# Two load streams of an eight-core layer kernel are issued from ScalarE's queue in place of SyncE's

## The chip, the cores and the metric

The kernel runs on all eight cores of one Trainium2 chip. Each core computes 2048 of the 16384 tokens with the same program; the cores exchange nothing. The metric is device microseconds of the slowest core. Matmul operands are bf16, inputs and the output are float32 in DRAM.

## What is computed

The reference, cut to what matters. Both weight matrices are 4096 x 4096; the mask is an int32 matrix of the same size, reduced to 32 x 32 blocks that are kept or dropped whole.

```python
xn = layernorm(x)                                   # over 4096 features
block = mask.reshape(128, 32, 128, 32).sum((1, 3)) > 0
s = einsum('bsk,nk->bsn', xn, weight * repeat(block))
y = einsum('bth,oh->bto', xn, W_base) + b_base
z = einsum('bth,erh->bter', xn, lora_A[active])     # 4 active experts, rank 8
alpha = softmax(log(prior[active]) + xn @ router_W.T [active] + router_b[active])
y += einsum('bteo,bte->bto', einsum('bter,eor->bteo', z, lora_B[active]) * 2, alpha)
out = x + s * silu(y)
```

## The kernel before

Features lie on partitions and tokens on the free axis, so x is read and the output written transposed. A core works through its 2048 tokens in two passes of 1024 (`TP`), p = 0 and 1. Each pass has three stages.

**Start stage** (`plan_ln`). For each of 32 feature chunks, x (128 x 1024) is loaded to one of two `xbuf`; ScalarE casts it to bf16 in `xn` (L521) and squares it (L525), and TensorE sums both over the features (L531, L540). In pass 0 the stage also reduces the mask: band b (128 rows of the mask, laid out so that sums over 32 columns are sums of halves) comes in four quarters of 128 x 1024 int32 through three buffers `mstage`, and VectorE halves each quarter five times (L400 to L415), which is called pooling below. A small matmul (L425) sums over 32 partitions. After the loop the pooled masks go through DRAM once and come back as `bmtexp`, a bf16 0/1 matrix. Then mean and variance are computed, and `xn` is normalised in place on VectorE (L599, L603).

**Adapter stage** (`plan_p2`, `plan_p2_alpha`). TensorE computes z and the router's logits, and a chain over ScalarE (exponential, L651), VectorE and TensorE gives `zw`, the adapter's activations weighted with alpha. Between the two, `w_prep_serial` makes the weights of iteration 0.

**Main loop** (`plan_iter`). 32 iterations i, one for each 128 output features. In iteration i TensorE runs, for each half tb of the 1024 tokens, 32 matmuls with the masked weight `wm` (L725), 32 with the base weight `wb` (L743) and one with `lB` (L751). `wm` and `wb` are double-buffered and made one iteration ahead: W quarters (128 x 1024 float32) go through two buffers `wstage` and are multiplied with `bmtexp` on VectorE (L488); base-weight quarters go through two buffers `wbstage` and are cast on ScalarE (L497). An iteration does this in two halves of two quarters. In each half tb, Silu (ScalarE, L764) reads the base sum, VectorE multiplies it with the masked sum (`sg`, L770), GpSimd adds x (L776), and GpSimd's queue stores the result. In iterations 0 to 28 of pass 0 the loop also loads and pools half of mask band i + 3 again; these results are not used by anything later.

**What sets the order.** The program is one flat list of operations. Each is appended to the queue of its engine in the order in which the Python code is run, and each engine works through its queue in order. The builder derives waits from the named buffers that an operation reads and writes: a load waits on its issuing queue until the earlier reader of its buffer is done, and whatever stands behind it on that queue waits too. A DMA is issued by `dma` on SyncE's queue or by `gdma` on GpSimd's; `dma` is line 284 in the trace, for all loads. Every load of x, W, base weights and masks is 512 KB and is issued by `dma`:

```python
dma(f"swb{sl}", wbstage[sl][:], d_wbp[i][:, q * 1024:(q + 1) * 1024],
    writes=[f"wbst{sl}"], tag=f"WBq_p{p}i{i}q{q}")
```

The order of one iteration of pass 0 in the code: load x(i+1); `w_loads_half(i+1, 0)`; `band_mask_half(i+3, 0)`, which issues the mask loads and appends the poolings; masked matmuls tb 0; `wm_mults_half` and `wb_casts_half` of half 0; `w_loads_half(i+1, 1)`; base matmuls tb 0; Silu, sg and add tb 0; matmuls tb 1; `wm_mults_half` and `wb_casts_half` of half 1; Silu, sg and add tb 1; store.

Of the kernel before, what the change touches and what calls it, by code (L numbers as in the profile page):

```python
# [185 lines left out]
def build_program():  # L186
    nc = bass.Bass("TRN2", target_bir_lowering=False)
    B = Builder()
# [3 lines left out]
    d_wbp = nc.dram_tensor("wbp", [NN, 128, D], F32, kind="ExternalInput").ap()  # L192
    d_mk = nc.dram_tensor("mkp", [D, D], I32, kind="ExternalInput").ap()
# [23 lines left out]
    wbstage = [E(nc.sbuf_tensor(f"wbstage{j}", [128, 1024], F32)) for j in range(2)]  # L217
    mstage = [E(nc.sbuf_tensor(f"mstage{j}", [128, 1024], I32)) for j in range(3)]
# [64 lines left out]
    def dma(semn, dst, src, reads=(), writes=(), waits=(), tag=""):  # L283
        return B.op("sync", (lambda e, d=dst, s=src: e.dma_start(out=d, in_=s)),  # L284
                    reads=reads, writes=writes, waits=waits,
                    inc=(semn, 16), tag=tag)

    def gdma(semn, dst, src, reads=(), writes=(), waits=(), tag="", slow=False):
        return B.op("gpsimd",
                    (lambda e, d=dst, s=src, sl=slow: e.dma_start(  # L290
                        out=d, in_=s, allow_slow_non_contiguous=sl)),
                    reads=reads, writes=writes, waits=waits,
                    inc=(semn, 16), tag=tag)
# [99 lines left out]
    def band_mask_half(b, h):  # L393
        for q in (2 * h, 2 * h + 1):
            sl = (b * 4 + q) % 3
            dma(f"sm{sl}", mstage[sl][:],
                d_mk[b * 128:(b + 1) * 128, q * 1024:(q + 1) * 1024],
                writes=[f"mst{sl}"], tag=f"mkq_b{b}q{q}")
            B.op("vector",
                 lambda e, sl=sl: e.tensor_add(mcB[:], mstage[sl][:, 0:512],  # L400
                                               mstage[sl][:, 512:1024]),
                 reads=[f"mst{sl}"], writes=["mcB"], tag=f"h1_b{b}q{q}")
            B.op("vector",
                 lambda e: e.tensor_add(mcC[:], mcB[:, 0:256], mcB[:, 256:512]),  # L404
                 reads=["mcB"], writes=["mcC"], tag=f"h2_b{b}q{q}")
            B.op("vector",
                 lambda e: e.tensor_add(mcB[:, 0:128], mcC[:, 0:128],  # L407
                                        mcC[:, 128:256]),
                 reads=["mcC"], writes=["mcB"], tag=f"h3_b{b}q{q}")
            B.op("vector",  # L410
                 lambda e: e.tensor_add(mcC[:, 0:64], mcB[:, 0:64],
                                        mcB[:, 64:128]),
                 reads=["mcB"], writes=["mcC"], tag=f"h4_b{b}q{q}")
            B.op("vector",
                 lambda e, q=q: e.tensor_add(pooled[:, q * 32:(q + 1) * 32],  # L415
                                             mcC[:, 0:32], mcC[:, 32:64]),
                 reads=["mcC"], writes=["pooled"], tag=f"h5_b{b}q{q}")

    def band_load_s2(b):
        band_mask_half(b, 0)  # L420
        band_mask_half(b, 1)
# [44 lines left out]
    def w_loads_half(p, i, h):  # L466
        for q in (2 * h, 2 * h + 1):
            sl = q % 2
            dma(f"sw{sl}", wstage[sl][:], d_wp[i][:, q * 1024:(q + 1) * 1024],
                writes=[f"wst{sl}"], tag=f"Wq_p{p}i{i}q{q}")  # L470
        for q in (2 * h, 2 * h + 1):
            sl = q % 2
            dma(f"swb{sl}", wbstage[sl][:], d_wbp[i][:, q * 1024:(q + 1) * 1024],
                writes=[f"wbst{sl}"], tag=f"WBq_p{p}i{i}q{q}")

    def wm_mults_half(p, i, h):
        dst = wm[i % 2]
# [24 lines left out]
    def w_prep_serial(p, i):  # L502
        for h in range(2):
            w_loads_half(p, i, h)
            wm_mults_half(p, i, h)
            wb_casts_half(p, i, h)

    def plan_ln(p):
        for kc in range(NK):
# [4 lines left out]
            if p == 0:  # L514
                mb = 4 + 2 * (kc % 2)
                band_mask_half(kc, 0)
                band_mask_half(kc, 1)
                band_pooledmm(kc, mb)
                band_pevac(kc, mb)
# [183 lines left out]
    def plan_iter(p, i):  # L703
# [5 lines left out]
        if i + 1 < NN:  # L709
            sl = (i + 1) % 2  # L710
            dma(f"sx{sl}", xbuf[sl][:],
                d_xt[(i + 1) * 128:(i + 2) * 128, p * TP:(p + 1) * TP],
                writes=[f"xb{sl}"], tag=f"xr_p{p}i{i + 1}")
            w_loads_half(p, i + 1, 0)
# [4 lines left out]
        for tb in range(2):  # L719
# [14 lines left out]
            if tb == 0:  # L734
                if i + 1 < NN:
                    wm_mults_half(p, i + 1, 0)
                    wb_casts_half(p, i + 1, 0)
                    w_loads_half(p, i + 1, 1)
# [20 lines left out]
            if tb == 1 and i + 1 < NN:  # L759
# [21 lines left out]
                 tag=f"res_p{p}i{i}t{tb}")  # L781

        gdma(f"so{i % 2}", d_out[i * 128:(i + 1) * 128, p * TP:(p + 1) * TP],
             out_sb[i % 2][:], reads=[f"o{i % 2}"], tag=f"st_p{p}i{i}")

    plan_startup()
    for p in range(NPASS):
# [6 lines left out]
            writes=["xb0"], tag=f"xr_p{p}i0")  # L794
# [117 lines left out]
if __name__ == "__main__":  # L912
    build_program()
    print("build ok")
```

How the kernel before makes its waits and increments, by code:

```python
        def run(eng):  # L810
            hw = {}
            own = B.ENG_SEM.get(name)
            for o in B.ops[name]:
                for w in o.waits:
                    if hw.get(w.sem, -1) >= w.count:
                        continue
                    eng.wait_ge(semh[w.sem], w.count)
                    hw[w.sem] = w.count
                if o.fn == "NOP_INC":
                    if name == "tensor":
                        ins = eng.matmul(pb[0][0:1, 0:1], ones1[0:1, 0:1],
                                         ones1[0:1, 0:1], start=True, stop=True)
                    elif name == "gpsimd":
                        ins = eng.memset(sgn_t[0:1, 0:1], 0.0)
                    elif name == "scalar":
                        ins = eng.copy(sgn_t[0:1, 0:1], sgn_t[0:1, 0:1])
                    else:
                        ins = eng.tensor_copy(sgn_t[0:1, 0:1], sgn_t[0:1, 0:1])
                    ins.then_inc(semh[o.inc[0]], o.inc[1])
                    continue
                if o.fn == "WAIT_ONLY":
                    continue
                ins = o.fn(eng)
                if o.inc is not None:
                    ins.then_inc(semh[o.inc[0]], o.inc[1])
```

## Time and profile before

| what | us |
|---|---|
| median of 2 runs | 2762.51 (2761.5 to 2763.52) |
| the profiled execution | 2777.1 |
| its span, core 1 (the slowest) | 2775.6 |
| spans of the other cores | 2722.5 to 2753.9 |

The profiled execution is one run. Its span goes from the first to the last instruction of core 1, and 1.5 us of the execution's time lie outside it. PE is TensorE's matmul row, PEld its weight load, DVE is VectorE, ACT ScalarE, POOL GpSimd, SP SyncE; a q behind a name is that engine's queue of DMA issues. "idle before" an instruction is the time its engine stood still, with an arrow to what ended it. The granted clock is given as a share of TensorE's full speed of 2.4 GHz.

### The profile page before, as it was taken

To read this page: it belongs to the slowest core of one execution; us is meant where nothing else is said; L and a number is where in the kernel's file an instruction comes from. 1 tells how busy PE (TensorE), PEld (TensorE's weight loads), DVE (VectorE), ACT (ScalarE), POOL (GpSimd) and SP (SyncE) were. 2 spreads that over 40 slices of the span, in tenths; PEclk is the share of its full clock that TensorE was granted. 3 is DMA by queue.
4 is the path that set the end of the run, shared out by engine and by line. 5 is a ranking of instruction groups with operands and counts; after the bars stand their busy time and mean duration, and the time that the engine had idled before them with its cause. 6 is when DMAs were issued, how large, how long until landed. Compare 5 with 4: busy or idle time off the path is not lost.

```text
span 2775.6 us, 27119 instructions; the slowest of 8 cores (2722.5 to 2775.6 us)
## 1 busy us (share of the span) xinstructions
PE 2123.9 (77%) x8955; PEld 891.5 (32%) x8955; DVE 854.7 (31%) x1545; ACT 524.4 (19%) x615; POOL 214.9 (8%) x196
## 2 busy tenths in 40 slices
PE   1112225788888888888888976379999999999998
PEld 0000001233333333333333421024444444444443
DVE  3666536322222222222222300832122222222221
ACT  2112230111111111111111136101111111212121
POOL 0000000000000000000000100001111011111111
PEclk9999999799999999999999975579999999999999
DMA  6888820355555556555556535024565656565652
GB/s 205 257 257 259 252 76 0 122 182 181 182 168 182 169 179 182 182 182 182 182 179 184 183 107 181 0 100 157 160 210 164 212 166 208 171 205 175 197 182 91
DMA packets 130505, 472.96 MB, mean 170 GB/s; under 512 B 15245, under 2 KB 15294, under 8 KB 130366
## 3 DMA queue, kind: packets, MB, share of 16 engines
q1 hardware_dynamic: 121150, 437.67, 51.2%
q0 software_dynamic: 9216, 33.56, 3.0%
q8 instruction: 73, 1.20, 0.2%
q14 instruction: 66, 0.54, 0.1%
HBM read 437.58 MB, written 33.59 MB: 170 GB/s over the span
## 4 chain that ended last, share of the span: by engine, by line
PE 40%; DMA 32%; DVE 14%; issue 5%; SPq 3%; ACT 3%; POOL 1%; DVEq 1%; ACTq 0%; POOLq 0%
DMA mstage<-mkp 20%; PE pb L725 18%; PE pb L743 18%; DMA wbstage<-wbp 9%; SPq L284 3%; DVE mcB L400 3%; DVE wm L488 3%; DMA xbuf<-xt 2%; DVE txn L599 2%; DVE xn L603 2%; POOL out_sb L776 1%; DVE mcC L404 1%; DVE mcB L407 1%; DVE sg_sb L770 1%; ACT g_sb L764 1%
## 5 line engine op out<-in xcount | busy, mean ns | idle before, releaser
L725 PE MATMUL pb<-xn,wm 128*128 128x512 bf16 x4096 | 965.3, 397 | 142.1 <-DVE wm L488 142.1
L743 PE MATMUL pb<-xn,wb 128*128 128x512 bf16 x4096 | 904.9, 379 | 0.0
L725 PEld LDWEIGHTS pb<-xn,wm 128*128 128x128 bf16 x4096 | 413.0, 101 | 680.4 <-issue 238.8
L497 ACT CAST wb<-wbstage 128x1024 bf16<-128x1024 f32 x256 | 267.9, 1046 | 1586.9 <-DMA wbstage<-wbp 1586.0
L743 PEld LDWEIGHTS pb<-xn,wb 128*128 128x128 bf16 x4096 | 400.7, 98 | 483.4
L488 DVE TENSOR_TENSOR wm<-wstage,bmtexp 128x1024 bf16<-128x1024 f32 x256 | 331.1, 1294 | 496.2 <-DMA wstage<-wp 488.9
L776 POOL TENSOR_TENSOR out_sb<-sg_sb,xbuf 128x512 f32<-128x512 f32 x128 | 178.0, 1391 | 2515.9 <-DVE sg_sb L770 2515.9
L400 DVE TENSOR_TENSOR mcB<-mstage 128x512 bf16<-128x512 int32 x186 | 128.9, 693 | 516.1 <-DMA mstage<-mkp 514.9
L770 DVE TENSOR_TENSOR sg_sb<-pb,g_sb 128x512 f32<-128x512 f32 x128 | 88.3, 690 | 532.2 <-ACT g_sb L764 532.2
L425 PE MATMUL pb<-e4p_sb,pooled 128*128 128x4 bf16 x32 | 5.3, 164 | 261.4 <-DVE pooled L415 261.4
L764 ACT ACTIVATE g_sb<-pb,b_sb 128x512 f32<-128x512 f32 x128 | 87.7, 685 | 201.5 <-PE pb L751 201.5
L521 ACT CAST xn<-xbuf 128x1024 bf16<-128x1024 f32 x64 | 66.9, 1045 | 288.3 <-DMA xbuf<-xt 288.3
L612 PE MATMUL pb<-xn,lA 128*128 128x512 bf16 x128 | 51.6, 482 | 80.3 <-DVE xn L603 80.3
L531 PE MATMUL pb<-xn,onesb_sb 128*1 128x512 bf16 x128 | 77.3, 604 | 28.4 <-ACT xn L521 28.3
L425 PEld LDWEIGHTS pb<-e4p_sb,pooled 128*128 128x128 bf16 x32 | 3.3, 104 | 289.4 <-issue 289.4
L540 PE MATMUL pb<-sq,onesb_sb 128*1 128x512 bf16 x128 | 78.8, 616 | 11.4 <-ACT sq L525 11.3
L525 ACT ACTIVATE sq<-xbuf 128x1024 bf16<-128x1024 f32 x64 | 67.4, 1053 | 0.0
L404 DVE TENSOR_TENSOR mcC<-mcB 128x256 bf16<-128x256 bf16 x186 | 54.4, 292 | 19.7 <-DVE mcB L400 0.5
L612 PEld LDWEIGHTS pb<-xn,lA 128*128 128x128 bf16 x128 | 12.8, 101 | 121.1 <-issue 114.0
L751 PE MATMUL pb<-zw,lB 128*128 128x512 bf16 x128 | 48.5, 379 | 0.0
L407 DVE TENSOR_TENSOR mcB<-mcC 128x128 bf16<-128x128 bf16 x186 | 41.9, 225 | 19.4 <-DVE mcC L404 0.3
L603 DVE TENSOR_TENSOR xn<-txn,sq 128x1024 bf16<-128x1024 bf16 x64 | 44.3, 692 | 7.1 <-DVE txn L599 0.8
(89 smaller groups left out, 417.5 us busy)
## 6 DMA issues: line engine op xcount, KB each, us to landing
wstage<-wp SPq DMA_DIRECT2D x256, 512.0 KB, 6.5
wbstage<-wbp SPq DMA_DIRECT2D x256, 512.0 KB, 8.6
mstage<-mkp SPq DMA_DIRECT2D x186, 512.0 KB, 7.0
xbuf<-xt SPq DMA_DIRECT2D x128, 512.0 KB, 4.9
out<-out_sb POOLq DMA_DIRECT2D x64, 512.0 KB, 8.7
wstage<-ap_ SPq DMA_DIRECT2D x4, 512.0 KB, 5.7
wbstage<-bp SPq DMA_DIRECT2D x4, 512.0 KB, 7.6
wstage<-rp SPq DMA_DIRECT2D x1, 256.0 KB, 7.7
```

Source lines behind the costliest of these rows:

```text
L284: return B.op("sync", (lambda e, d=dst, s=src: e.dma_start(out=d, in_=s)), reads=reads, writes=writes, waits=waits, inc=(semn, 16), tag=tag)
L400: lambda e, sl=sl: e.tensor_add(mcB[:], mstage[sl][:, 0:512], mstage[sl][:, 512:1024]),
L404: lambda e: e.tensor_add(mcC[:], mcB[:, 0:256], mcB[:, 256:512]),
L488: return e.tensor_tensor(o, i1, i2, ALU.mult)
L497: lambda e, q=q, sl=sl, dst=dst: e.copy(dst[:, q * 1024:(q + 1) * 1024], wbstage[sl][:]),
L540: lambda e, kc=kc, tb2=tb2, sl=sl: e.matmul(pb[2 + tb2][0:1, :], onesb[:], sq[:, sl * 1024 + tb2 * TB: sl * 1024 + (tb2 + 1) * TB], start= ...
L603: lambda e, xsl=xsl: e.tensor_sub(xsl, txn[:], mrb_all),
L725: return e.matmul(pb[sbank][:], wm[i % 2][:, kc * 128:(kc + 1) * 128], xn[:, kc * TP + tb * TB: kc * TP + (tb + 1) * TB], start=(kc == 0), ...
L743: return e.matmul(pb[ybank][:], wb[i % 2][:, kc * 128:(kc + 1) * 128], xn[:, kc * TP + tb * TB: kc * TP + (tb + 1) * TB], start=(kc == 0), ...
L764: lambda e, tb=tb, ybank=ybank, i=i: e.activation(g_sb[:, tb * TB:(tb + 1) * TB], pb[ybank][:], AF.Silu, bias=b_sb[:, i:i + 1], scale=1.0),
L770: lambda e, tb=tb, sbank=sbank: e.tensor_mul(sg_sb[:, tb * TB:(tb + 1) * TB], pb[sbank][:], g_sb[:, tb * TB:(tb + 1) * TB]),
L776: lambda e, tb=tb, i=i: e.tensor_tensor(out_sb[i % 2][:, tb * TB:(tb + 1) * TB], sg_sb[:, tb * TB:(tb + 1) * TB], xbuf[i % 2][:, tb * TB:( ...
```

## The change

A helper `adma` is added that issues a DMA on ScalarE's queue, otherwise equal to `dma`. The mask loads and the base-weight loads use it. Everything else stays.

```diff
+    def adma(semn, dst, src, reads=(), writes=(), waits=(), tag=""):
+        return B.op("scalar", (lambda e, d=dst, s=src: e.dma_start(out=d, in_=s)),
+                    reads=reads, writes=writes, waits=waits,
+                    inc=(semn, 16), tag=tag)
+
...
     def band_mask_half(b, h):
         for q in (2 * h, 2 * h + 1):
             sl = (b * 4 + q) % 3
-            dma(f"sm{sl}", mstage[sl][:],
-                d_mk[b * 128:(b + 1) * 128, q * 1024:(q + 1) * 1024],
-                writes=[f"mst{sl}"], tag=f"mkq_b{b}q{q}")
+            adma(f"sm{sl}", mstage[sl][:],
+                 d_mk[b * 128:(b + 1) * 128, q * 1024:(q + 1) * 1024],
+                 writes=[f"mst{sl}"], tag=f"mkq_b{b}q{q}")
...
         for q in (2 * h, 2 * h + 1):
             sl = q % 2
-            dma(f"swb{sl}", wbstage[sl][:], d_wbp[i][:, q * 1024:(q + 1) * 1024],
-                writes=[f"wbst{sl}"], tag=f"WBq_p{p}i{i}q{q}")
+            adma(f"swb{sl}", wbstage[sl][:],
+                 d_wbp[i][:, q * 1024:(q + 1) * 1024],
+                 writes=[f"wbst{sl}"], tag=f"WBq_p{p}i{i}q{q}")
```

In the main loop of pass 0, SyncE's queue held the loads of one iteration and the first of the next in this row; `xt` is x, `wp` W, `wbp` the base weights, `mkp` the mask:

```order
L284 DMA xbuf<-xt 128x1024
L284 DMA wstage<-wp 128x1024 x2
L284 DMA wbstage<-wbp 128x1024 x2
L284 DMA mstage<-mkp 128x1024 x2
L284 DMA wstage<-wp 128x1024 x2
L284 DMA wbstage<-wbp 128x1024 x2
```

Of these SyncE keeps x and the four W quarters in a row. The others stand on ScalarE now. Its queue from the weights of iteration 0 on (L503 is the base-weight cast, L657 the exponential, L770 Silu in the changed file's numbers):

```order
L289 DMA wbstage<-wbp 128x1024 x2
L503 CAST wb<-wbstage 128x1024 x2
L289 DMA wbstage<-wbp 128x1024 x2
L503 CAST wb<-wbstage 128x1024 x2
L657 ACTIVATE esb<-pb,ce_sb 4x512 x2
L289 DMA wbstage<-wbp 128x1024 x2
L289 DMA mstage<-mkp 128x1024 x2
L503 CAST wb<-wbstage 128x1024 x2
L289 DMA wbstage<-wbp 128x1024 x2
L770 ACTIVATE g_sb<-pb,b_sb 128x512
L503 CAST wb<-wbstage 128x1024 x2
L770 ACTIVATE g_sb<-pb,b_sb 128x512
```

The loads for the next iteration now stand behind the second Silu of the iteration before and ahead of the casts. Before, the same place of ScalarE's queue held no loads:

```order
L497 CAST wb<-wbstage 128x1024 x4
L651 ACTIVATE esb<-pb,ce_sb 4x512 x2
L497 CAST wb<-wbstage 128x1024 x2
L764 ACTIVATE g_sb<-pb,b_sb 128x512
L497 CAST wb<-wbstage 128x1024 x2
L764 ACTIVATE g_sb<-pb,b_sb 128x512
```

In the start stage of pass 0, ScalarE's queue now has the four mask loads of a band ahead of the cast and the square of x, and the first of them behind the small startup operations:

```order
L332 CAST a_f<-actv_sb 1x4
L352 ACTIVATE ab_sb<-dt_sb 4x16
L382 ACTIVATE lp_sb<-rbse 4x1
L289 DMA mstage<-mkp 128x1024 x4
L527 CAST xn<-xbuf 128x1024
L531 ACTIVATE sq<-xbuf 128x1024
```

SyncE had these four between two loads of x and now issues the 32 loads of x one behind the other, each as soon as its buffer is free.

## Rows read from the trace of the kernel before

**Rows 1.** The page's first line: the span and the cores.

```profile
span 2775.6 us, 27119 instructions; the slowest of 8 cores (2722.5 to 2775.6 us)
```

**Rows 2.** The chain that ended last, shares of the span by line.

```profile
DMA mstage<-mkp 20%; PE pb L725 18%; PE pb L743 18%; DMA wbstage<-wbp 9%; SPq L284 3%; DVE mcB L400 3%; DVE wm L488 3%; DMA xbuf<-xt 2%; DVE txn L599 2%; DVE xn L603 2%; POOL out_sb L776 1%; DVE mcC L404 1%; DVE mcB L407 1%; DVE sg_sb L770 
```

**Rows 3.** Waits: us in total, times, longest us.

```profile
PE pb L725 <- DVE wm L488: 142.1, 28, 6.9
```

**Rows 4.** Windows: length, busy us of PE, PEld, DVE, ACT, POOL, PEclk, DMA share, GB/s.

```profile
200.00:300.00 100.00, 19.22 (x49) 4.77 (x46) 62.40 (x206) 19.69 (x20) 0.00 (x0) 1.00 0.85 257
800.00:1000.00 200.00, 173.73 (x741) 75.30 (x742) 47.08 (x82) 32.11 (x36) 17.27 (x17) 0.92 0.58 179
1900.00:2100.00 200.00, 200.00 (x928) 90.63 (x927) 46.94 (x43) 38.25 (x42) 24.67 (x21) 1.00 0.60 190
```

**Rows 5.** Line 725 on core 1 in pass 0 and pass 1: ns min/median/max, first to last start.

```profile
L725 PE MATMUL pb<-xn,wm x2048: 376/379/634, 525.1 to 1620.7; 128*128 128x512 bf16 x187
...
L725 PE MATMUL pb<-xn,wm x2048: 379/379/634, 1863.0 to 2755.5; 128*128 128x512 bf16 x187
```

**Rows 6.** Timeline, pass 0: start, us, instruction, [idle before <-releaser].

```profile
905.34 9.96 PE L725 MATMUL pb<-xn,wm 128*128 128x512 bf16 x32 [5.01 <-DVE wm L488]
```

**Rows 7.** Timeline of an iteration of pass 1 and the next one's start.

```profile
1921.08 7.07 PE L725 MATMUL pb<-xn,wm 128*128 128x512 bf16 x32
1921.40 0.69 ACT L764 ACTIVATE g_sb<-pb,b_sb 128x512 f32<-128x512 f32 x1 [3.88 <-PE pb L751]
...
1949.14 7.07 PE L725 MATMUL pb<-xn,wm 128*128 128x512 bf16 x32
```

**Rows 8.** Windows inside an iteration of pass 0.

```profile
905.00:912.00 7.00, 6.66 (x18) 2.50 (x19) 0.88 (x2) 2.68 (x3) 1.83 (x2) 0.56 0.12 19
912.00:920.00 8.00, 8.00 (x39) 3.63 (x37) 0.00 (x0) 0.00 (x0) 0.00 (x0) 1.00 0.98 311
...
928.00:933.00 5.00, 5.00 (x25) 2.25 (x23) 4.38 (x10) 0.00 (x0) 0.00 (x0) 1.00 0.00 1
```

**Rows 9.** The chain in order of time, one iteration: start, us, what.

```profile
910.43 0.33 SPq L284
...
913.37 12.86 DMA mstage<-mkp
...
928.24 0.70 DVE mcB L400
...
930.17 1.24 DVE wm L488
...
947.58 0.33 SPq L284
```

**Rows 10.** Mask loads in pass 0's loop, 560 to 1520 us: issue, landing.

```profile
L284 SPq DMA_DIRECT2D mstage<-mkp x56: 384/606/797, 561.2 to 1515.7; - x56
...
DMA to landing us min/median/max: 9.9/12.4/14.8
```

**Rows 11.** The page's DMA issues: KB each, median us to landing.

```profile
wstage<-wp SPq DMA_DIRECT2D x256, 512.0 KB, 6.5
```

**Rows 12.** Timeline of the startup.

```profile
26.98 13.66 SPq L284 DMA_DIRECT2D mstage<-mkp  x4
...
38.63 0.20 ACT L377 ACTIVATE lp_sb<-rbse 4x1 f32<-4x1 f32 x1 [2.24 <-DVE rbse L373]
...
39.54 0.69 DVE L400 TENSOR_TENSOR mcB<-mstage 128x512 bf16<-128x512 int32 x1
```

**Rows 13.** Loads of x in the start stage, 30 to 360 us.

```profile
L284 SPq DMA_DIRECT2D xbuf<-xt x31: 327/328/514, 40.7 to 345.8; - x31
```

**Rows 14.** Timeline: ScalarE before the exponential of pass 0.

```profile
494.91 1.05 ACT L497 CAST wb<-wbstage 128x1024 bf16<-128x1024 f32 x1 [76.47 <-DMA wbstage<-wbp]
```

**Rows 15.** Line 725 on core 6 in pass 0 and pass 1.

```profile
L725 PE MATMUL pb<-xn,wm x2048: 376/379/634, 535.6 to 1585.7; 128*128 128x512 bf16 x187
...
L725 PE MATMUL pb<-xn,wm x2048: 379/379/634, 1836.1 to 2728.7; 128*128 128x512 bf16 x187
```

## The prediction

> **What bounds the kernel now.** I read the span first: core 1 is the slowest of the eight, and its page is used below [rows 1]. Then the chain that ended last: the mask load stands in it with 20% of the span, the base-weight load with 9%, beside 36% for the two large matmul lines [rows 2]. PE should carry this kernel, so where does a DMA stand in its way? The waits say where: PE waited 142.1 us, in 28 waits, for the DVE product that makes `wm` [rows 3].
>
> The windows place this wait. In the second pass PE is busy 200.00 of 200 us at clock 1.00; in the first, between 800 and 1000 us, 173.73 at 0.92. In the start stage the DMA engines are 85% busy and move 257 GB/s [rows 4]. The first and last start of the `wm` matmuls put a size on it. In pass 0 they lie 1620.7 - 525.1 = 1095.6 us apart, in pass 1 2755.5 - 1863.0 = 892.5 us, for the same 32 iterations [rows 5]. So pass 0 carries 203.1 us that pass 1 doesn't. 142.1 of them are the wait itself, the other 61 mostly clock: after 5.01 us of waiting a block of 32 matmuls takes 9.96 us [rows 6], against 7.07 us in an iteration without a wait [rows 7]. In that stretch the granted clock is 0.56, so it was at the 1.2 GHz level for most of it [rows 8].
>
> The chain in order of time shows why each iteration of pass 0 waits. SP issues x at 910.43, when POOL has freed its buffer; W, base weights and masks follow in line. The second mask step leaves at 913.37 and takes 12.86 us to land. DVE pools two quarters until 930.17 and makes the first two quarters of `wm`; only then may SP issue W quarters 2 and 3 and, behind them, base-weight quarters 2 and 3. ACT casts those, and only behind the casts comes the second Silu, which stands before sg, the residual add and the next x load at 947.58. That ring is 947.58 - 910.43 = 37.15 us long, and PE isn't in it [rows 9]. PE needs 28.06 us (1921.08 to 1949.14) [rows 7].
>
> **The change in the loop.** It moves no byte and takes no computing instruction away: all 256 base-weight loads (2 x 32 x 4) and 186 mask loads (32 x 4 + 29 x 2) go from SP's queue to ACT's. What it cuts is the ring. I set T = 0 at PE's start of an iteration. The last Silu of the iteration before ends at T+1.0 (1921.40 + 0.69 - 1921.08) [rows 7]. ACT then issues two base-weight and two mask loads. A mask issue takes 606 ns on SP [rows 10]; with the gaps I count 0.65 us each on ACT, so the last goes out at T+3.6, no longer behind sg, POOL, x and W. SP's x and two W leave from about T+3.4, after the residual add. Seven loads and a store are 8 x 0.524 = 4.19 MB; at the 311 GB/s of the full stretch 912:920 [rows 8] that is 13.5 us from T+1.5, so the last mask has landed at about T+15.0. Pooling a quarter takes 1.93 us (928.24 to 930.17) [rows 9] and the two products 2.56: DVE is done at T+19.5 and W quarter 3 leaves at T+19.6. With the median landing of 6.5 us [rows 11] it is there at T+26.1, its product (1.23) done at T+27.3. PE wants it at T+28.06. So even with today's landing time the wait is just gone, by 0.7 us. I expect more slack: ACT issues base-weight quarters 2 and 3 at about T+9, when it has cast 0 and 1, and all ten transfers up to then (5.24 MB, 16.9 us) have moved by T+18.4; so W has the engines to itself, 1.05 MB, 3.4 us. Then the slack is some 3 us. The bound on the other side: a mask lands up to 14.8 us after issue in pass 0 [rows 10]. From T+3.6 this is T+18.4 in place of T+15.0 and, with the 6.5 us, leaves a wait of 2.7 us per iteration.
>
> ACT's own price: six issues cost 3.9 us per iteration. They are over before the first Silu (T+14.4), and the mask buffers they wait for were emptied an iteration ago. Behind them on ACT stand casts and Silus, and for these wait PE (through `wb`, needed at T+28 + 7), sg and POOL; slack of 7 us and more hides 3.9. In pass 1 nothing waits on PE now. Base weights then share the engines with W from T+1 on, which can delay the first `wm` quarters by a few us before a need at T+28; I count nothing there. If that cover were gone, it would be the same few us 31 times, rival A's price.
>
> The Trainium skill ("DMA: Bandwidth & Descriptors", Rules for kernel authors) states that spreading loads over SP, ACT and GpSimd doesn't add bandwidth, because all run on the same 16 DMA engines, and saves only issue time. Read strictly that speaks against the change. The trace agrees that bytes aren't what is short: between 928 and 933 us, in the middle of the ring, the engines stood at a share of 0.00 and 1 GB/s [rows 8]; what can be gained is order. The same page (Queues, rings and completion order) has each DMA engine take turns between queue rows at packet level. By that rule mask and W land together at T+15; in strict order of issue the masks would be in near T+9 and W still at T+15. PE's wait is gone under both.
>
> **The start stage, pass 0.** Two effects. First, the first mask leaves SP at 26.98 us. On ACT it stands behind the casts of lA, lB, lR and the logarithm of the prior, which ends at 38.83 us. With the 6.5 us of a W load [rows 11] it lands at 45.4, where the first pooling started at 39.54: 6 us, less some 2 because the lB loads no longer share with masks: +4 [rows 12]. Second, the period of a band. 30 x issues from 40.7 to 345.8 us make 10.17 us [rows 13] for 2.62 MB. ACT now runs cast and square of x (2.1 us) between the masks of two bands. But mask 0 of the next band waits anyway for a pooling, 1.93 us after the one that released mask 3. So ACT is late by at most 0.7 us (0.5 of issue + 2.1 - 1.93), 22 us for 32 bands, while x, on a queue of its own, goes out a whole band earlier and fills gaps. The ceiling of that is the idle 15%: 10.17 x 0.15 x 32 = 49 us. Wholly in series, four issues (2.6) and 2.1 us per band would be +150 us; that I keep as a rival. Between -49 and +22 I take -8 us: today's rate is the nearest row, and 85% full engines leave less to find than an empty stretch would.
>
> **Between the stages.** At 494.91 us ACT waits for a base-weight quarter that stood behind W in SP's queue, and the exponential stands behind this cast and the next, 1.05 us each [rows 14]. Base weights now arrive during normalisation: -2 us.
>
> **The sum.** Core 1: 2777.1 - 203.1 = 2574.0. But the slowest core changes: core 6 starts its loop at 535.6 and has 1836.1 - 1585.7 = 250.4 us between its two loops [rows 15]. 535.6 + 892.5 + 250.4 + 892.5 = 2571.0; from the last start of a `wm` matmul to the end core 1 has 2775.6 - 2755.5 = 20.1, and 1.5 lie around the span: 2592.6. Then +4, -8 and -2: 2586.6, given as 2586 us. The profiled 2777.1 lies 14.6 above the median of 2762.51. I put that excess on core 1's waits in pass 0, which go, so I don't take it off again.
>
> **Rivals.** (A) The wait stays in part. For: by today's landing times the slack is only 0.7 us, and landing times scatter up to 14.8 us. Against: the empty 5 us in the ring. Half of 28 iterations with 2.7 us of wait and 2.89 of clock each are 78 us: 2664. (B) The move doesn't do what it says: what the masks wait for is bandwidth, and the ring re-forms at the same length. 2586.6 + 203.1 = 2790, or with start-stage gains about 2765. Against it stands the 0.00 row. (C) Slower: ACT, in order, becomes the new line. A mask issue that waits for DVE holds cast and square of x, which hold the next masks: +150 us in the start stage. In the loop six issues stand before casts and Silu, 3.9 us in 29 iterations, 113 us, if the masks land no earlier. 2777 + 263 = 3040. It decides only where the loop gains nothing, or where a band loses more than 203/32 = 6.3 us, and all of ACT's work in a band is 4.7. (D) The loop as forecast and the start stage filled to its ceiling: 2586 - 41 = 2545.
>
> **Chances.** Forecast 0.75, A 0.12, B 0.05, C 0.03, D 0.05. A measurement of this kernel tells about 2% (55 us) from no change. Under 2707 us lie the forecast, A and D: 0.92. Within 2% lies B: 0.05. Slower: 0.03. The range goes from D's 2545 to A's 2664, taken as 2665; it leaves out B, C and the ends of A.
>
> **What would show it.** Right: no wait of PE on the `wm` product in pass 0, clock 1.00 there, first to last `wm` start near 893 us in both passes, and 257 GB/s or a little more in the start stage. Wrong: PE still waits for `wm` and the clock falls to half behind it; or a band takes over 11 us with ACT held at a mask issue; or Silu is late behind issues. If PE's wait moves to the `wb` casts, ACT is the new line.

## The result, and the profile after

The changed kernel took 2602.07 us (median of 11 runs; the lowest is 2585.43) against 2769.81 us for the kernel before in the same sessions (10 runs). Both medians contain executions in which one die ran longer at a lower clock; without these they are 2592.0 and 2766.3 us, and every ratio, interval and time below is taken without them. The ratio is 0.9388 with a 95% interval of 0.9345 to 0.9432. The forecast was 2586 us, 0.936 of 2762.51. The profiled execution took 2588.2 us, and its slowest core, now core 7, has a span of 2586.7 us.

The chain that ended last, shares of the span by engine and by line, of the changed kernel (the loads' lines: `mkp` mask, `wp` W, `wbp` base weights):

```profile
PE 69%; DMA 15%; DVE 9%; issue 3%; ACT 2%; SPq 0%; DVEq 0%; POOL 0%; ACTq 0%; POOLq 0%
PE pb L731 32%; PE pb L749 32%; DMA mstage<-mkp 9%; DMA wstage<-wp 3%; DMA xbuf<-xt 2%; DVE mcB L405 2%; DVE xn L609 2%; DVE txn L605 2%; PE pb L757 1%; ACT sq L531 1%; PE pb L626 1%; DVE wm L494 1%; DMA wbstage<-bp 1%; PE pb L618 1%; DVE m
```

The two large matmul lines are now 64% of the chain, where [rows 2] had 36%. The mask load is down from 20% to 9%. All of its pieces but one lie in the start stage; the one in the loop is a load of 13.60 us that leaves at 1127.12. Loads of `wbp` no longer appear; `wbstage<-bp` is a load of the startup. The waits (us in total, times, longest us), with the one that answers to [rows 3] last:

```profile
POOL out_sb L782 <- DVE sg_sb L776: 2341.6, 128, 548.0
ACT g_sb L770 <- PE pb L757: 1024.4, 118, 13.4
...
PE pb L731 <- DVE wm L494: 3.8, 4, 1.7
```

PE's wait fell from 142.1 us in 28 waits to 3.8 us in 4. Silu on ScalarE, which stood behind casts before, now mostly waits for PE: the loop has turned from DMA setting PE's pace to PE setting it. Where PE does still wait, the old chain is there. The load from 1127.12 is followed by its pooling, a product of `wm`, a W load of 6.59 us and the last products. The windows (columns as in [rows 4]) and the first and last start of the `wm` matmuls in each pass (as in [rows 5], core 7):

```profile
200.00:300.00 100.00, 19.92 (x50) 5.16 (x50) 61.54 (x206) 18.96 (x19) 0.00 (x0) 1.00 0.86 258
...
800.00:1000.00 200.00, 199.85 (x927) 90.45 (x926) 70.28 (x118) 40.47 (x44) 21.61 (x21) 1.00 0.69 227
```

```profile
L731 PE MATMUL pb<-xn,wm x2048: 376/379/634, 528.8 to 1426.7; 128*128 128x512 bf16 x187
...
L731 PE MATMUL pb<-xn,wm x2048: 379/379/631, 1674.5 to 2566.6; 128*128 128x512 bf16 x187
```

In pass 0 PE is busy 199.85 of 200 us at clock 1.00 (173.73 at 0.92 before). The loop of pass 0 takes 897.9 us from first to last start where [rows 5] had 1095.6, and pass 1 takes 892.1 as before. The start stage still moves 258 GB/s at a DMA share of 0.86, as in [rows 4].

One iteration of pass 0 of the changed kernel, from the timeline of core 7 (start us, us, instruction, idle before):

```profile
814.20 7.07 PE L731 MATMUL pb<-xn,wm 128*128 128x512 bf16 x32
814.51 0.69 ACT L770 ACTIVATE g_sb<-pb,b_sb 128x512 f32<-128x512 f32 x1 [8.84 <-PE pb L757]
...
815.49 0.82 ACTq L289 DMA_DIRECT2D mstage<-mkp  x2
...
817.61 0.33 SPq L284 DMA_DIRECT2D xbuf<-xt  x1
...
821.49 1.44 ACTq L289 DMA_DIRECT2D wbstage<-wbp  x2
...
825.84 0.69 DVE L405 TENSOR_TENSOR mcB<-mstage 128x512 bf16<-128x512 int32 x1 [1.14 <-DMA mstage<-mkp]
...
832.67 1.22 DVE L494 TENSOR_TENSOR wm<-wstage,bmtexp 128x1024 bf16<-128x1024 f32 x1 [1.02 <-DMA wstage<-wp]
...
840.53 1.23 DVE L494 TENSOR_TENSOR wm<-wstage,bmtexp 128x1024 bf16<-128x1024 f32 x1 [3.41 <-DMA wstage<-wp]
...
842.25 7.07 PE L731 MATMUL pb<-xn,wm 128*128 128x512 bf16 x32
```

The masks leave at T+1.3 and T+1.7 (T = 814.20), ahead of x. The second has been waited for until 825.84, T+11.6. But the last product of the iteration ends at 840.53 + 1.23, T+27.6, and PE starts the next iteration at T+28.05. Only half a microsecond is left in this iteration, and what came last is W, not the mask. Over the iterations from 560 to 1400 us the median of what is left is 0.8 to 2.6 us, core by core, and 1.3 us on core 7.

### The profile page after: what moved, and what is told of

It reads as the page before. It is cut to its first block, busy times and chain, and to the rows that moved or that the text cites. A ratio compares the mean times of both kernels' runs of the same rounds, so it can differ in the third digit from the quotient of the medians.

```text
span 2586.7 us, 26709 instructions; the slowest of 8 cores (2569.1 to 2586.7 us)
## 1 busy us (share of the span) xinstructions
PE 2066.2 (80%) x8955; PEld 880.5 (34%) x8955; DVE 854.9 (33%) x1545; ACT 528.6 (20%) x615; POOL 200.3 (8%) x196
## 4 chain that ended last, share of the span: by engine, by line
PE 69%; DMA 15%; DVE 9%; issue 3%; ACT 2%; SPq 0%; DVEq 0%; POOL 0%; ACTq 0%; POOLq 0%
PE pb L731 32%; PE pb L749 32%; DMA mstage<-mkp 9%; DMA wstage<-wp 3%; DMA xbuf<-xt 2%; DVE mcB L405 2%; DVE xn L609 2%; DVE txn L605 2%; PE pb L757 1%; ACT sq L531 1%; PE pb L626 1%; DVE wm L494 1%; DMA wbstage<-bp 1%; PE pb L618 1%; DVE mcC L409 1%
## 5 line engine op out<-in xcount | busy, mean ns | idle before, releaser
L731 PE MATMUL pb<-xn,wm 128*128 128x512 bf16 x4096 | 909.2, 380 | 4.0 <-DVE wm L494 3.8
L731 PEld LDWEIGHTS pb<-xn,wm 128*128 128x128 bf16 x4096 | 401.3, 98 | 494.1 <-issue 15.2
L494 DVE TENSOR_TENSOR wm<-wstage,bmtexp 128x1024 bf16<-128x1024 f32 x256 | 329.5, 1287 | 648.4 <-DMA wstage<-wp 647.3
L503 ACT CAST wb<-wbstage 128x1024 bf16<-128x1024 f32 x256 | 267.2, 1044 | 382.6 <-DMA wbstage<-wbp 380.2
L782 POOL TENSOR_TENSOR out_sb<-sg_sb,xbuf 128x512 f32<-128x512 f32 x128 | 163.4, 1277 | 2341.6 <-DVE sg_sb L776 2341.6
L770 ACT ACTIVATE g_sb<-pb,b_sb 128x512 f32<-128x512 f32 x128 | 88.0, 687 | 1076.2 <-PE pb L757 1024.4
L527 ACT CAST xn<-xbuf 128x1024 bf16<-128x1024 f32 x64 | 66.8, 1044 | 300.2 <-DMA mstage<-mkp 203.1
L546 PE MATMUL pb<-sq,onesb_sb 128*1 128x512 bf16 x128 | 78.3, 612 | 11.3 <-ACT sq L531 11.1
L409 DVE TENSOR_TENSOR mcC<-mcB 128x256 bf16<-128x256 bf16 x186 | 54.3, 292 | 19.7 <-DVE mcB L405 0.5
L618 PEld LDWEIGHTS pb<-xn,lA 128*128 128x128 bf16 x128 | 12.7, 101 | 121.1 <-issue 114.0
```

Of the source, the lines that this page charges most:

```text
L494: return e.tensor_tensor(o, i1, i2, ALU.mult)
L503: lambda e, q=q, sl=sl, dst=dst: e.copy(dst[:, q * 1024:(q + 1) * 1024], wbstage[sl][:]),
L618: return e.matmul(pb[tb2][:], lA[:, kc * 128:(kc + 1) * 128], xn[:, kc * TP + tb2 * TB: kc * TP + (tb2 + 1) * TB], start=(kc == 0), stop=( ...
L731: return e.matmul(pb[sbank][:], wm[i % 2][:, kc * 128:(kc + 1) * 128], xn[:, kc * TP + tb * TB: kc * TP + (tb + 1) * TB], start=(kc == 0), ...
L770: lambda e, tb=tb, ybank=ybank, i=i: e.activation(g_sb[:, tb * TB:(tb + 1) * TB], pb[ybank][:], AF.Silu, bias=b_sb[:, i:i + 1], scale=1.0),
L782: lambda e, tb=tb, i=i: e.tensor_tensor(out_sb[i % 2][:, tb * TB:(tb + 1) * TB], sg_sb[:, tb * TB:(tb + 1) * TB], xbuf[i % 2][:, tb * TB:( ...
```

## The experiments

The theory was the ring: the masks left SyncE's queue last of seven loads and landed last, VectorE had their pooling ahead of the products of `wm`, and W quarters 2 and 3 could leave only when a product had emptied their buffer. Two more lines of the kernel before, beside those of [rows 9], show which queue holds what (the landing times are those of the two W loads at 910.91):

```profile
910.91 0.80 SPq L284 DMA_DIRECT2D wstage<-wp  x2
...
931.48 1.66 SPq L284 DMA_DIRECT2D wstage<-wp  x2
```

```profile
DMA to landing us min/median/max: 6.7/7.7/8.8
```

W quarters 0 and 1 were in by about 920, but VectorE made their products only at 930.17, behind the two poolings. The mask loads were all issued by 914.7, so it was not their place ahead of W quarters 2 and 3 on SyncE's queue that held W. It was VectorE's order, together with masks that came late: they left 8.0 us after PE had begun the iteration (913.37 against 905.34 in [rows 6]), behind x, which had waited for the residual add, and behind four other loads.

The theory's rivals were a shortage of bandwidth, the need for a second queue as such, and ScalarE as a new line. The changed files number lines otherwise, and a product of `wm` is L494 or L488.

**Masks alone on ScalarE's queue (e1).**

```diff
-            adma(f"swb{sl}", wbstage[sl][:],
+            dma(f"swb{sl}", wbstage[sl][:],
```

Expected: 

> Only the mask loads go to ScalarE's queue; base-weight loads stay on SyncE's behind W. Ring theory (what cost 203 us is that W quarters 2 and 3 stood behind mask, pooling and product in SyncE's line): one cut is enough, because masks leave behind the second Silu and are pooled before T+15. PE's wait on wm in pass 0 under 20 us (142.1 before), time 2590 to 2620. Rival, both cuts are needed: the second Silu still stands behind casts whose loads follow W quarters 2 and 3, so about half of the wait stays, 60 to 80 us, time 2660 to 2700.

Measured: 2587.57 us, ratio 0.937 (0.9286 to 0.9455). No core shows any wait of PE on `wm`; on core 5 the pass-0 loop is 533.7 to 1426.1, 892.4 us. The whole gain is there without the base weights, so the rival falls.

**Base weights alone on ScalarE's queue (e2).**

```diff
-            adma(f"sm{sl}", mstage[sl][:],
+            dma(f"sm{sl}", mstage[sl][:],
```

Expected: 

> Only the base-weight loads go to ScalarE's queue; masks stay on SyncE's behind x and two W quarters. Ring theory: the second Silu is no longer late, so x goes out at T+3.4 and the masks at T+5.3, two loads earlier than before; by today's landing times W quarter 3 is ready at about T+28 to 29, so waits of 0 to 1.5 us stay: 10 to 40 us in all, time 2600 to 2660. Rival, the masks' place in SyncE's line is the whole cause: nothing gained, over 100 us of waits, time above 2720.

Measured: 2647.07 us, ratio 0.9599 (0.9469 to 0.9728). From its waits, and an iteration of its timeline:

```profile
PE pb L731 <- DVE wm L494: 53.2, 23, 5.8
```

```profile
800.40 7.07 PE L731 MATMUL pb<-xn,wm 128*128 128x512 bf16 x32 [0.96 <-DVE wm L494]
...
804.14 1.29 SPq L284 DMA_DIRECT2D mstage<-mkp  x2
...
818.06 0.69 DVE L405 TENSOR_TENSOR mcB<-mstage 128x512 bf16<-128x512 int32 x1 [16.92 <-DMA mstage<-mkp]
...
823.22 1.66 SPq L284 DMA_DIRECT2D wstage<-wp  x2
...
829.16 1.23 DVE L494 TENSOR_TENSOR wm<-wstage,bmtexp 128x1024 bf16<-128x1024 f32 x1 [0.52 <-DMA wstage<-wp]
830.54 7.07 PE L731 MATMUL pb<-xn,wm 128*128 128x512 bf16 x32 [1.92 <-DVE wm L494]
```

Masks behind x and W are waited for until T+17.7 (818.06 - 800.40) and W leaves at T+22.8. Silu is on time, so some of the ring is cut, but the products come 1 to 2 us late. The theory's direction held, and the time lies in its range, but its size was low: 46 to 54 us of waits, core by core, where 10 to 40 were expected. Both cuts help alone (by 4% and by 6%), and they don't add.

**One queue, masks last (e3).** Loads as before, but in the loop masks and poolings come behind W and base weights.

```diff
-        if banding and 3 <= i + 3 <= 31:
-            band_mask_half(i + 3, 0)
...
                 wb_casts_half(p, i + 1, 1)
+                if banding and 3 <= i + 3 <= 31:
+                    band_mask_half(i + 3, 0)
```

Expected: 

> The kernel before with one queue for all loads, but in the loop the mask loads and their poolings come last in the iteration, behind W and base-weight quarters 2 and 3 and behind the wm products. Order theory: a second queue isn't needed, only the masks must not stand ahead of W; masks leave at about T+16, are pooled by T+27, and pass 0 has no wait of PE: 2590 to 2620. Rival, a second queue is what helps (issue time, or two lines served in turns): PE's wait stays over 60 us, time above 2660.

Measured: 2583.45 and 2617.97 us, ratio 0.9408 (0.9228 to 0.9588). The mean of the two lies in the order theory's range, but the profiled execution, a third one of 2626.61 us, has 20 to 32 us of wait on six cores and under 3 us on two, so "no wait of PE" was wrong, and so were the rival's over 60 us. The timeline of core 5 told why some wait stayed:

```profile
824.99 0.68 ACT L763 ACTIVATE g_sb<-pb,b_sb 128x512 f32<-128x512 f32 x1
...
827.20 0.69 DVE L400 TENSOR_TENSOR mcB<-mstage 128x512 bf16<-128x512 int32 x1
...
829.26 0.69 DVE L769 TENSOR_TENSOR sg_sb<-pb,g_sb 128x512 f32<-128x512 f32 x1
...
831.50 0.33 SPq L284 DMA_DIRECT2D xbuf<-xt  x1
```

Silu ends at 825.67, but sg stands on VectorE behind the second pooling and starts at 829.26, 3.6 us after it. In e1, without poolings in the way, sg starts 0.2 us after Silu's end. The next x, and all loads behind it, leave later by the difference.

**One queue, poolings behind the second sg (e10).** The same call, now behind the store at the end of the iteration.

```diff
              out_sb[i % 2][:], reads=[f"o{i % 2}"], tag=f"st_p{p}i{i}")
+        if banding and 3 <= i + 3 <= 31:
+            band_mask_half(i + 3, 0)
```

Expected: 

> One queue for all loads as before; in the loop, mask loads and poolings come behind everything else of the iteration, the poolings behind the second sg on VectorE. In e3 the poolings stood ahead of the second sg and held it (829.26 us against the end of Silu at 825.67), which made the next x load late. Theory: with that gone no wait of PE on wm stays (20 to 32 us in e3): under 5 us, time 2575 to 2595. Rival, base-weight casts behind SyncE's line are what made e3's waits: 15 to 30 us stay, time 2610 to 2630.

Measured: 2585.9 us, ratio 0.934 (0.9321 to 0.9359). One wait of 0.2 us on `wm` is left on core 3. So a second queue is not needed: with all loads on SyncE, the place of the masks and their poolings gives the whole gain. e3 and e10 move both. No run moves only the poolings behind the products and leaves the loads in place, so whether VectorE's order alone would be enough is open.

**No masks in the loop (e4).** The call is removed; this leaves out loads and poolings whose results nothing reads.

```diff
-        if banding and 3 <= i + 3 <= 31:
-            band_mask_half(i + 3, 0)
```

Expected: 

> The kernel before without the loads and poolings of mask halves in the loop of pass 0 (58 loads, 30 MB, whose results nothing uses). This is the ceiling of what masks in the loop can cost. Theory: pass 0 then runs like pass 1, 892 us from first to last wm matmul, time 2590 to 2600 or a few us less than the change. Rival, pass 0 has another cause of waiting that the change also removed (late base weights): 2640 or more.

Measured: 2573.88 us, ratio 0.932 (0.9242 to 0.9399), no wait of PE on `wm`. Pass 0 has no second cause of waiting. The time is 16 us under the expected 2590 to 2600. The loop takes 892 to 894 us, as expected, but it starts at 517.0 us on average over the cores, against 525.8 in the changed kernel. That this version is also faster than the change is likely, but the intervals of the two ratios overlap.

**Where the start stage's masks are issued (e5, e6).** e5 is the change with the start stage's masks on SyncE; e6 is the kernel before with only these on ScalarE. `band_mask_half` gets the issuing function as an argument.

```diff
-                band_mask_half(kc, 0)
-                band_mask_half(kc, 1)
+                band_mask_half(kc, 0, dma)
+                band_mask_half(kc, 1, dma)
...
-            band_mask_half(i + 3, 0)
+            band_mask_half(i + 3, 0, adma)
```

Expected, e5: 

> The change in the loop and for all base weights, but the start stage's mask loads stay on SyncE's queue. Theory: the first pooling starts at 39 instead of 44 us and the band period is the same, so the main loop of pass 0 starts 3 to 6 us earlier on average over the cores: 2595 against 2600, within noise. Rival, ScalarE's queue made the start stage faster (x a band earlier): this kernel is 10 us or more slower than the change.

Expected, e6: 

> Only the start stage's mask loads go to ScalarE's queue, loop masks and base weights as before. Theory: nothing but the later first mask, +4 us: wait on wm in pass 0 as before, 110 to 145 us, span 2735 to 2785. Rival C (ScalarE in order becomes the line of the start stage): the 32 bands take 30 us longer or more.

Measured: e5 2584.62 us, ratio 0.9303 (0.9185 to 0.942), with 1.5 to 8.2 us of wait on `wm` on six cores. Its loop starts at 519.7 us on average over the eight cores, against 525.8 in the changed kernel and 522.0 before. e6, one execution of 2776.93 us: spans of 2710 to 2775 us, and 95 to 138 us of wait on `wm` in 28 waits on each core, as before. From first to last pooling e6 takes 321.3 us on average over the cores; the kernel before takes 318.3, the change 319.3. All profiles with three mask buffers together say more: the five programs with these masks on ScalarE (the change, e1, e6, e7, e8) take 319.3 to 322.6 us, mean 321.2, and the seven with them on SyncE (the kernel before, e2, e3, e4, e5, e9, e10) take 314.0 to 321.9, mean 317.0. So the move costs the start stage the late first mask and, it seems, about 4 us more over the 32 bands; single programs scatter by as much. Rival C's 30 us or more fall: ScalarE is held at mask issues for 203.1 us in the changed kernel, shown as idle time ahead of the x casts. In the kernel before it stood idle there for x, and no engine's wait on ScalarE grew by such an amount.

```profile
ACT xn L527 <- DMA mstage<-mkp: 203.1, 25, 10.0
```

**The change without loop masks (e7) and with twice as many (e8).** e7 drops the call from the changed kernel; e8 adds a second one.

```diff
             band_mask_half(i + 3, 0)
+            band_mask_half(i + 3, 1)
```

Expected, e7: 

> The change without the unused mask halves in the loop. Theory: PE is the bound of both passes already, so 30 MB less buys only the last few us of wait (3.8 on the slowest core): 0 to 6 us faster than the change. Rival, the loads still cost something that waits don't show: 15 us or more.

Expected, e8: 

> The change with both halves of a mask band in the loop: 12 loads of 512 KB and a store, 7.34 MB per iteration, at 311 GB/s 23.6 us, and four poolings (7.7 us) ahead of the wm products on VectorE. Theory (slack of about 3 us by order): the last mask lands near T+18.5, products are done near T+23, W quarter 3 is ready at T+31 to 32, so PE waits 3 to 5 us in each of 28 iterations with the clock falling behind it: 100 to 200 us slower than the change. Rival, there is slack enough and only bandwidth counts (23.6 under 28): PE's wait stays under 30 us, less than 50 us slower.

Measured: e7 2583.49 us, ratio 0.9323 (0.9231 to 0.9416), which the intervals don't separate from the change; the last 3.8 us of wait are gone. e8, one run: 2642.1 us, some 50 us above the change, not 100 to 200. PE waited 44.4 us in 17 waits on core 1, and 30 to 41 us on the others, so the rival's under 30 us of wait fails too, if narrowly. The timeline of core 1 shows why PE waited in 17 iterations and not in all 28:

```profile
804.16 0.69 ACT L771 ACTIVATE g_sb<-pb,b_sb 128x512 f32<-128x512 f32 x1 [4.40 <-PE pb L758]
...
808.66 10.00 PE L732 MATMUL pb<-xn,wm 128*128 128x512 bf16 x32 [4.60 <-DVE wm L494]
...
832.21 1.22 DVE L494 TENSOR_TENSOR wm<-wstage,bmtexp 128x1024 bf16<-128x1024 f32 x1 [0.44 <-DMA wstage<-wp]
...
839.65 7.07 PE L732 MATMUL pb<-xn,wm 128*128 128x512 bf16 x32
```

When PE waits 4.60 us, the Silu of the iteration before is already done at 804.85, and the first mask and base-weight loads of the next iteration leave on ScalarE's queue while PE still waits. The next products end at 833.43, 6.2 us before PE needs them. So a late iteration is followed by an early one. My expectation had priced each iteration as if it started the ring anew.

**Only the 58 loop masks on ScalarE's queue (e9).** e5 with the base weights back on SyncE.

```diff
-            adma(f"swb{sl}", wbstage[sl][:],
+            dma(f"swb{sl}", wbstage[sl][:],
```

Expected: 

> Only the 58 mask loads of the loop go to ScalarE's queue; start-stage masks and all base weights stay on SyncE's. Theory after the runs so far: these 58 loads carry the whole gain of the 442 that the change moves. PE's wait on wm in pass 0 under 5 us, pass-0 loop 893 us, loop start at 522 us on average over the cores as in the kernel before (526 in the change): 2575 to 2595. Rival, the gain needs the base weights out of SyncE's line when the masks of the start stage are there: over 2620.

Measured: 2577.42 us, ratio 0.9314 (0.9288 to 0.934), no wait of PE on `wm`, loop start at 517.6 us on average. Of 442 moved loads these 58 carry the gain. In the landing times of masks in the loop (560 to 1400 us, min/median/max, from issue) the cost of company shows; e9 on core 4, and the changed kernel on core 7:

```profile
DMA to landing us min/median/max: 5.8/6.9/8.6
```

```profile
DMA to landing us min/median/max: 5.6/9.2/14.7
```

The cores differ: the medians are 4.7 to 6.9 us in e9, 7.2 to 12.1 in the changed kernel and 11.3 to 12.7 in the kernel before.

**Four mask buffers in place of three (e11, e12).** The kernel of e4 with a fourth `mstage`; two pairs of small adapter buffers share one each for the space.

```diff
-    mstage = [E(nc.sbuf_tensor(f"mstage{j}", [128, 1024], I32)) for j in range(3)]
+    mstage = [E(nc.sbuf_tensor(f"mstage{j}", [128, 1024], I32)) for j in range(4)]
...
-            sl = (b * 4 + q) % 3
+            sl = (b * 4 + q) % 4
```

Expected, e11: 

> The kernel before without the loop's unused mask halves, and with four mask buffers in place of three (two small pairs of adapter buffers share one each to make room). Theory: the start stage's period of 10.17 us per band is set by three mask buffers in flight, with the DMA engines at 0.85 of the time; a fourth brings it toward the 8.65 us of full engines: 15 to 45 us off the start stage, time 2530 to 2560 against 2574 of the version without loop masks. Rival, memory bandwidth under all eight cores sets it: landing times grow instead, under 5 us gained.

Expected, e12: 

> The same kernel as e11, timed in more rounds because its four times lay 2544 to 2670. Theory of the buffers: median 2540 to 2555, 20 to 35 us under the version without loop masks and three buffers. Rival, bandwidth sets the start stage and the profile of e11 was a lucky run: median 2570 or more.

Measured: e11 took 2543.66 and 2546.12 us, inside its range. (The other two, 2617.46 and 2669.61 us, are among those left out.) e12 has a median of 2556.97 over five runs between 2554 and 2561, ratio 0.9234 (0.9181 to 0.9287): 2 us above its range, and far from the rival's 2570. Windows of the start stage, e4 and then e11:

```profile
200.00:300.00 100.00, 19.93 (x50) 5.16 (x50) 63.41 (x211) 20.56 (x21) 0.00 (x0) 1.00 0.87 264
```

```profile
200.00:300.00 100.00, 21.93 (x55) 5.68 (x55) 68.23 (x231) 22.04 (x22) 0.00 (x0) 1.00 0.95 287
```

First to last pooling takes 314.0 us in e4 and 284.5 and 291.9 in e11 and e12, averages over the cores. The three buffers did hold the start stage, and a second queue did nothing about that. In time e12's median is 17 us under e4's and e11's two runs are 28 to 30; the intervals of e4's and e12's ratios overlap, so the stage's 22 to 30 us are the firmer number.

## Why the prediction was right, and where a term was off

**The ring (right, shown).** The forecast took 203.1 us off core 1 because PE's wait and the clock behind it would go. Pass 0's loop fell to 897.9 us on the slowest core, to 899.4 on core 3, and to between 892.1 and 894.9 us on the other six. e4 and e10 show the same from the other side: without loop masks, or with them last on the same queue, the wait is gone too. The prediction had the path right, through pooling and product to W quarters 2 and 3. Bandwidth (rival B) wasn't what was short: the changed kernel moves 227 GB/s in that stretch, against 179 before.

**What comes last in an iteration (right in sum, wrong in its parts).** I had the last mask at T+15.0 and W quarter 3's product done at T+27.3. Measured in the iteration above: mask at T+11.6, product at T+27.6. The masks were faster, because issues on ScalarE are closer together (0.48 us for each of a pair, not the 0.65 I took from the 606 ns on SyncE) and leave before x. W quarters 0 and 1 were slower: they took 12.3 and 13.6 us to land, with base-weight quarters 2 and 3, out at T+7.3, beside them, and their products were done at T+19.7. I had T+19.5 for that, but with the pooling of the masks as the last to end.

The step that failed is "so W has the engines to itself, 1.05 MB, 3.4 us. Then the slack is some 3 us." W quarter 3 did have them to itself: the base weights were in at 832.34 and quarter 2 at 835.63. It still took 6.4 us to land, and the windows after it left (columns as in [rows 4]) show the engines first idle and then moving little:

```profile
L284 SPq DMA_DIRECT2D wstage<-wp x1: 328/328/328, 834.0 to 834.0; - x1
...
DMA to landing us min/median/max: 6.4/6.4/6.4
```

```profile
835.00:836.00 1.00, 1.00 (x7) 0.41 (x6) 0.37 (x1) 0.00 (x0) 1.00 (x1) 1.00 0.00 0
836.00:837.00 1.00, 1.00 (x6) 0.49 (x5) 1.00 (x1) 0.00 (x0) 0.03 (x1) 1.00 0.24 45
837.00:838.00 1.00, 1.00 (x7) 0.45 (x5) 0.12 (x1) 0.00 (x0) 0.00 (x0) 1.00 0.98 180
```

So bytes over 311 GB/s didn't price this load at the end of the chain; the median landing of 6.5 us in [rows 11] did. Why a lone load takes so long no run here isolates. The sum that I had made with it, and then set aside for the 3 us, gave 0.7 us of slack; the loop has 0.8 to 2.6.

What did cost slack is the company of the base weights. With them on SyncE, behind W, 4 us are left in the iteration of e1 below (medians of 4.2 to 5.7 us, core by core, and 4.5 to 5.3 in e9): the last product is done at 836.68 + 3.43 = 840.11 and PE needs it at 844.21. The rival A that I gave 0.12 was therefore close: 3.8 us of wait is its beginning.

```profile
830.17 7.07 PE L731 MATMUL pb<-xn,wm 128*128 128x512 bf16 x32
836.68 3.43 DVE L494 TENSOR_TENSOR wm<-wstage,bmtexp 128x1024 bf16<-128x1024 f32 x2
844.21 7.07 PE L731 MATMUL pb<-xn,wm 128*128 128x512 bf16 x32
```

**Order against issue time.** The Trainium skill ("DMA: Bandwidth & Descriptors", Rules for kernel authors) has spreading over queues not add bandwidth and save only issue time. The runs agree with its first half in so far as bytes weren't short, and e10 shows that one queue is enough. Its second half is too narrow as a rule for time. Moving 58 loads off an in-order queue gave 7%, some 190 us, where their issue time is 58 x 0.606 = 35 us (an estimate from [rows 10]). Taking turns between queue rows (the Trainium skill, "DMA: Bandwidth & Descriptors", Queues, rings and completion order) fits the 12.4 us median of [rows 10] becoming 6.9 in e9, where masks have a queue to themselves, and 9.2 in the change, where base weights stand ahead. But masks also leave before x and W in these two, which would shorten their landing in strict order of issue too; no run here isolates it.

**The clock's share.** Of the 203.1 us, 142.1 were wait. The same relation holds where PE waits on `wm` in other runs. In e2, core 1: 957.1 us from first to last start with 49.7 us of wait, so 64.7 us over 892.4. In e8, core 1: 953.0 with 44.4, so 60.6 over. A microsecond of this wait costs 1.3 to 1.4 us on most cores, and 1.2 to 1.6 at the ends; one block in e8 ran 10.00 us behind a 4.60 us wait, as in [rows 6].

**The start stage (sum of its two terms -4, measured +5).** First mask: +4 predicted, and the first pooling starts 3.9 us later on average over the cores (42.1 against 38.2). Band period: -8 predicted, measured +1 (319.3 against 318.3 us), within its bounds of -49 and +22; over all programs it is +4, so the sign was wrong. The step that failed is "x ... fills gaps". The gap was one of mask buffers: e11 and e12 found 22 to 30 us with a fourth.

**Between the stages.** -2 predicted; from last pooling to loop start the cores take 164.4 us on average, 165.6 before, so -1.

**The slowest core.** Core 6 with its late start and 250.4 us between loops was not a property of the core. In the changed kernel the loops start between 521 and 530 us and core 7 is last, by few microseconds: 528.8 + 897.9 + 247.8 + 892.1 + 20.1 = 2586.7. The forecast has 535.6 less the 6 us of its last three terms for the start, so 529.6, which is 0.8 too much; its loop is 5.4 us too short and its time between the loops 2.6 too long. The start came out only because two errors cancelled: the loops start 4 us later on average (525.8 against 522.0), where I had them earlier, and core 7 starts 3.0 us behind that average, where core 6 was 13.6 behind. So 2586 against 2588.2 in the profiled execution, and 2592.0 as the median, is luck to that digit.

## What to carry to other kernels

When a load stands in the chain, follow what waits behind it before counting bytes, on its issuing queue and on the engine that uses it: here 58 loads that nothing needed soon, with poolings ahead of the products of `wm`, cost 7%, though the DMA engines stood idle in the middle of each iteration. First ask whether the blocking load can be left out (e4). If not, it can be issued last with its work behind everything else (e10), or earlier on a queue of its own (e9); the runs don't separate the two. Only the stream that blocks should move, because others that go with it compete with the load that is needed next. Where an in-order engine's poolings or casts move along, look at which operation they now hold (e3). And price the last load of a chain by its landing time, not by bytes over bandwidth.

## What the runs showed that I had not expected

A loop with a late load corrects itself: a wait of 4.60 us in e8 gave the next iteration 6.2 us of slack, so twice the masks cost 44 us of waits in 17 iterations. And a second stream on the new queue undid part of what the first had won: masks land 12.4 us after issue in the kernel before, 9.2 with the base weights beside them and 6.9 without, and W's last product has 4 us of slack in e1 and 0.5 in the change, in the iterations shown.
